# Products of two constants in front of 41 waiting steps of TensorE

### What is the reference?

```python
x = x + tanh(g_xattn[0]) * L0_xattn(layernorm(x), ctx, router, W_q, b_q, itok)  # top 2 of 64 sets, softmax, mix
x = x + tanh(g_ffn[0]) * L0_ffn(layernorm(x), ...)    # 32 experts, top 6, capacity 192, and a shared expert
x = x + tanh(g_xattn[1]) * L1_xattn(layernorm(x), ctx, ctx)   # 16 heads, causal, 64 keys
x = x + tanh(g_ffn[1]) * L1_ffn(layernorm(x), ...)    # 8 experts, top 2, and a shared expert
```

### What was edited?

41 steps called `rest` are put into TensorE's list, 34 in the first stage and 7 in the third. Each is a run of 1 to 14 products of the 128 x 128 identity with itself, in float32, written to 128 columns of a PSUM bank. Nothing reads them and they signal nothing (their count in the order is 0). Each waits for the load of the identity and, where given, for the step of ScalarE or VectorE that last read the bank. There are 138 such products in the first stage, 37 of them ahead of the first transpose, and 34 in the third. The order of the other steps and what they wait for stay as they were. In the diff the old lists are left out, which are the new ones without the words that begin with `rest`. A row of `RESTS` is the number of products, the bank, and the step of ScalarE and that of VectorE that are waited for.

```diff
+PE_1 = "rest.0 qbias rest.1 mean.0 rest.2 flip.0.0 mean.1 flip.0.1 query flip.0.2 flip.0.3 rest.3 flip.1.0 rest.4 flip.1.1 match.0 flip.1.2 flip.1.3 matcht.0 rest.5 match.1 rest.6 matcht.1 flip.2.0 rest.7 wturn.0 rest.8 mix.0.0 mix.0.1 mean.2 flip.2.1 rest.9 flip.2.2 flip.2.3 wturn.1 mix.0.2 mix.0.3 match.2 mix.1.0 mix.1.1 mean.3 matcht.2 mix.1.2 rest.10 flipb.0.0 rest.11 flipb.0.1 mix.1.3 rest.12 flipb.0.2 rest.13 wturn.2 flipb.0.3 rest.14 mix.2.0 route.0 rest.15 routet.0 mix.2.1 mix.2.2 flip.3.0 rest.16 flipb.1.0 mix.2.3 rest.17 flipb.1.1 rest.18 count.0 flipb.1.2 rest.19 flipb.1.3 rest.20 route.1 flip.3.1 flip.3.2 routet.1 rest.21 flip.3.3 rest.22 list.0 match.3 upp.0.0 matcht.3 count.1 gate.0.0 flipb.2.0 rest.23 flipb.2.1 rest.24 flipb.2.2 gate.0.1 upp.0.1 flipb.2.3 rest.25 route.2 down1.0.0 wturn.3 routet.2 rest.26 mix.3.0 mix.3.1 list.1 mix.3.2 mix.3.3 upp.1.0 rest.27 gate.1.0 down1.0.1 flipb.3.0 flipb.3.1 rest.28 count.2 flipb.3.2 rest.29 flipb.3.3 rest.30 route.3 upp.1.1 routet.3 upp.2.0 gate.1.1 list.2 down1.0.2 gate.2.0 rest.31 down1.1.0 count.3 down1.1.1 upp.2.1 gate.2.1 down1.0.3 down1.1.2 list.3 rest.32 down1.1.3 rest.33 down1.2.0 down1.2.1 down1.2.2 turn.0 down1.2.3"
...
+PE_3 = "rest.34 gates.0 upps.0 rest.35 gates.1 kflip.0 upps.1 rest.36 flip3.0.0 downs.0 flip3.0.1 downs.1 flip3.0.2 downs.2 flip3.0.3 downs.3 route1.0 up3.0.0 gate3.0.0 up3.0.1 routet1.0 aflip.0 gate3.0.1 gate3.0.2 up3.0.2 ascore.0 up3.0.3 gate3.0.3 count1.0 up3.0.4 gate3.0.4 pflip.0 gate3.0.5 av.0 down3.0.0 flip3.1.0 down3.0.1 kflip.1 flip3.1.1 down3.0.2 aflip.1 flip3.1.2 flip3.1.3 ascore.1 down3.0.3 gate3.1.0 up3.1.0 pflip.1 gate3.1.1 up3.1.1 up3.1.2 gate3.1.2 av.1 gate3.1.3 route1.1 up3.1.3 gate3.1.4 kflip.2 gate3.1.5 aflip.2 up3.1.4 ascore.2 routet1.1 down3.1.0 rest.37 pflip.2 down3.1.1 av.2 count1.1 down3.1.2 flip3.2.0 flip3.2.1 kflip.3 down3.1.3 aflip.3 flip3.2.2 flip3.2.3 ascore.3 route1.2 gate3.2.0 routet1.2 up3.2.0 gate3.2.1 pflip.3 up3.2.1 count1.2 gate3.2.2 av.3 up3.2.2 up3.2.3 gate3.2.3 gate3.2.4 flip3.3.0 flip3.3.1 up3.2.4 flip3.3.2 flip3.3.3 gate3.2.5 route1.3 down3.2.0 down3.2.1 down3.2.2 routet1.3 gate3.3.0 down3.2.3 up3.3.0 gate3.3.1 up3.3.1 up3.3.2 gate3.3.2 gate3.3.3 count1.3 up3.3.3 rest.38 gate3.3.4 gate3.3.5 up3.3.4 rest.39 down3.3.0 down3.3.1 down3.3.2 down3.3.3 rest.40 turnl1"
...
+RESTS = [
+    (14, 0, None, None),
+    (14, 0, None, None),
+    (9, 0, None, None),
+    (3, 2, None, None),
+    (3, 3, None, None),
+    (2, 4, None, None),
+    (2, 4, None, None),
+    (2, 5, None, None),
+    (2, 5, None, None),
+    (8, 6, ('msb',), None),
+    (2, 6, ('msb',), None),
+    (1, 6, ('msb',), None),
+    (14, 6, ('msb',), None),
+    (3, 6, ('msb',), None),
+    (1, 6, ('msb',), None),
+    (2, 6, ('msb',), None),
+    (4, 2, None, ('xadd', 1, 2)),
+    (2, 7, None, ('means', 3)),
+    (14, 7, None, ('means', 3)),
+    (5, 7, None, ('means', 3)),
+    (3, 7, None, ('means', 3)),
+    (5, 4, None, ('xadd', 2, 2)),
+    (3, 4, None, ('xadd', 2, 2)),
+    (3, 5, None, ('xadd', 2, 3)),
+    (3, 6, ('matchc', 3), None),
+    (2, 6, ('matchc', 3), None),
+    (1, 7, None, ('score', 3)),
+    (1, 1, None, ('mul', 0, 1)),
+    (4, 4, ('routec', 2), None),
+    (1, 0, None, ('accx', 0, 0)),
+    (2, 0, None, ('accx', 0, 0)),
+    (1, 6, ('routec', 3), None),
+    (1, 0, None, ('accx', 0, 2)),
+    (1, 0, None, ('accx', 0, 2)),
+    (3, 2, ('silu', 30), None),
+    (4, 2, ('silu', 30), None),
+    (14, 2, ('silu', 30), None),
+    (3, 6, ('routec1', 1), None),
+    (1, 5, ('pt', 3), None),
+    (5, 5, ('pt', 3), None),
+    (4, 5, ('pt', 3), None),
+]
...
-        PE = Order({}, PE_1, pe2, PE_3, pe4)
+        PE = Order(dict(rest=0), PE_1, pe2, PE_3, pe4)
...
-        pe_end1, pe_end2, pe_end3 = (Order({}, *t).total for t in ((PE_1,), (PE_1, pe2), (PE_1, pe2, PE_3)))
+        pe_end1, pe_end2, pe_end3 = (Order(dict(rest=0), *t).total for t in ((PE_1,), (PE_1, pe2), (PE_1, pe2, PE_3)))
...
-                if kind == "query":
+                if kind == "rest":
+                    n, bank, act_step, dve_step = RESTS[b]
+                    e.wait_ge(l_id, 16)
+                    if act_step:
+                        e.wait_ge(s_act, av(*act_step))
+                    if dve_step:
+                        e.wait_ge(s_dve, dv(*dve_step))
+                    for _ in range(n):
+                        e.matmul(PB[bank][:, 0:128], ident, ident, start=True, stop=True)
+                    continue
+                elif kind == "query":
                     e.wait_ge(l_qw, 32)
```

More of the change, by code:

```diff
@@ L55, in constants @@
     return c, l1
-PE_1 = "qbias mean.0 flip.0.0 mean.1 flip.0.1 query flip.0.2 flip.0.3 flip.1.0 flip.1.1 match.0 flip.1.2 flip.1.3 matcht.0 match.1 matcht.1 flip.2.0 wturn.0 mix.0.0 mix.0.1 mean.2 flip.2.1 flip.2.2 flip.2.3 wturn.1 mix.0.2 mix.0.3 match.2 mix.1.0 mix.1.1 mean.3 matcht.2 mix.1.2 flipb.0.0 flipb.0.1 mix.1.3 flipb.0.2 wturn.2 flipb.0.3 mix.2.0 route.0 routet.0 mix.2.1 mix.2.2 flip.3.0 flipb.1.0 mix.2.3 flipb.1.1 count.0 flipb.1.2 flipb.1.3 route.1 flip.3.1 flip.3.2 routet.1 flip.3.3 list.0 match.3 upp.0.0 matcht.3 count.1 gate.0.0 flipb.2.0 flipb.2.1 flipb.2.2 gate.0.1 upp.0.1 flipb.2.3 route.2 down1.0.0 wturn.3 routet.2 mix.3.0 mix.3.1 list.1 mix.3.2 mix.3.3 upp.1.0 gate.1.0 down1.0.1 flipb.3.0 flipb.3.1 count.2 flipb.3.2 flipb.3.3 route.3 upp.1.1 routet.3 upp.2.0 gate.1.1 list.2 down1.0.2 gate.2.0 down1.1.0 count.3 down1.1.1 upp.2.1 gate.2.1 down1.0.3 down1.1.2 list.3 down1.1.3 down1.2.0 down1.2.1 down1.2.2 turn.0 down1.2.3"
+PE_1 = "rest.0 qbias rest.1 mean.0 rest.2 flip.0.0 mean.1 flip.0.1 query flip.0.2 flip.0.3 rest.3 flip.1.0 rest.4 flip.1.1 match.0 flip.1.2 flip.1.3 matcht.0 rest.5 match.1 rest.6 matcht.1 flip.2.0 rest.7 wturn.0 rest.8 mix.0.0 mix.0.1 mean.2 flip.2.1 rest.9 flip.2.2 flip.2.3 wturn.1 mix.0.2 mix.0.3 match.2 mix.1.0 mix.1.1 mean.3 matcht.2 mix.1.2 rest.10 flipb.0.0 rest.11 flipb.0.1 mix.1.3 rest.12 flipb.0.2 rest.13 wturn.2 flipb.0.3 rest.14 mix.2.0 route.0 rest.15 routet.0 mix.2.1 mix.2.2 flip.3.0 rest.16 flipb.1.0 mix.2.3 rest.17 flipb.1.1 rest.18 count.0 flipb.1.2 rest.19 flipb.1.3 rest.20 route.1 flip.3.1 flip.3.2 routet.1 rest.21 flip.3.3 rest.22 list.0 match.3 upp.0.0 matcht.3 count.1 gate.0.0 flipb.2.0 rest.23 flipb.2.1 rest.24 flipb.2.2 gate.0.1 upp.0.1 flipb.2.3 rest.25 route.2 down1.0.0 wturn.3 routet.2 rest.26 mix.3.0 mix.3.1 list.1 mix.3.2 mix.3.3 upp.1.0 rest.27 gate.1.0 down1.0.1 flipb.3.0 flipb.3.1 rest.28 count.2 flipb.3.2 rest.29 flipb.3.3 rest.30 route.3 upp.1.1 routet.3 upp.2.0 gate.1.1 list.2 down1.0.2 gate.2.0 rest.31 down1.1.0 count.3 down1.1.1 upp.2.1 gate.2.1 down1.0.3 down1.1.2 list.3 rest.32 down1.1.3 rest.33 down1.2.0 down1.2.1 down1.2.2 turn.0 down1.2.3"
@@ L63 @@
 SP_1 = "acc2.1 acc2.0 hn.0.0 hn.0.1 acc2.2 acc2.3 hn.0.2 hn.1.0 hn.1.1 hn.2.0 hn.2.1 acc.3.0 acc.0.0 hn.3.0 hw.0 hn.0.3 hn.3.1 hn.2.2 hn.1.2 acc.0.1 hn.3.2 hn.1.3 hw.1 acc.3.1 hn.3.3 acc.3.2 acc.3.3 acc.0.2 hn.2.3 hw.3 hw.2 acc.1.0 acc.1.1 acc.0.3 acc.2.0 acc.2.1 acc.1.2 acc.1.3 acc.2.2 acc.2.3"
-PE_3 = "gates.0 upps.0 gates.1 kflip.0 upps.1 flip3.0.0 downs.0 flip3.0.1 downs.1 flip3.0.2 downs.2 flip3.0.3 downs.3 route1.0 up3.0.0 gate3.0.0 up3.0.1 routet1.0 aflip.0 gate3.0.1 gate3.0.2 up3.0.2 ascore.0 up3.0.3 gate3.0.3 count1.0 up3.0.4 gate3.0.4 pflip.0 gate3.0.5 av.0 down3.0.0 flip3.1.0 down3.0.1 kflip.1 flip3.1.1 down3.0.2 aflip.1 flip3.1.2 flip3.1.3 ascore.1 down3.0.3 gate3.1.0 up3.1.0 pflip.1 gate3.1.1 up3.1.1 up3.1.2 gate3.1.2 av.1 gate3.1.3 route1.1 up3.1.3 gate3.1.4 kflip.2 gate3.1.5 aflip.2 up3.1.4 ascore.2 routet1.1 down3.1.0 pflip.2 down3.1.1 av.2 count1.1 down3.1.2 flip3.2.0 flip3.2.1 kflip.3 down3.1.3 aflip.3 flip3.2.2 flip3.2.3 ascore.3 route1.2 gate3.2.0 routet1.2 up3.2.0 gate3.2.1 pflip.3 up3.2.1 count1.2 gate3.2.2 av.3 up3.2.2 up3.2.3 gate3.2.3 gate3.2.4 flip3.3.0 flip3.3.1 up3.2.4 flip3.3.2 flip3.3.3 gate3.2.5 route1.3 down3.2.0 down3.2.1 down3.2.2 routet1.3 gate3.3.0 down3.2.3 up3.3.0 gate3.3.1 up3.3.1 up3.3.2 gate3.3.2 gate3.3.3 count1.3 up3.3.3 gate3.3.4 gate3.3.5 up3.3.4 down3.3.0 down3.3.1 down3.3.2 down3.3.3 turnl1"
```

### What does the profiler show before the change?

One profiled execution on the slowest core, in us unless ns is written; L12 is line 12 of the kernel. 1 busy time (PEld: TensorE's weight loads), 2 busy tenths in 40 slices (PEclk: granted clock), 3 DMA queues, 4 the chain that ended last, 5 costly groups with the idle time before them and its releaser, 6 DMA issues.

```text
span 1164.6 us, 14445 instructions
## 1 busy us (share of the span) xinstructions
PE 1035.3 (89%) x4765; PEld 743.8 (64%) x4765; DVE 654.8 (56%) x1357; ACT 442.1 (38%) x609; POOL 318.9 (27%) x243
## 2 busy tenths in 40 slices
PE   1876899989989999996899999899589999999995
PEld 1533444478878888882576757565367777777773
DVE  3677778734434554443884468222366666666662
ACT  1434433033333443330344332210155555555552
POOL 0000000125535555541020022002124443434432
PEclk9977899999999999999899999899799999999998
DMA  9511003399999999956405121358523333333330
GB/s 321 185 57 61 19 21 111 133 322 268 285 294 263 266 261 275 266 101 188 147 10 108 39 36 11 45 208 297 218 46 63 59 64 67 54 69 69 60 64 9
DMA packets 57097, 158.35 MB, mean 136 GB/s; under 512 B 11795, under 2 KB 12307, under 8 KB 51616
## 3 DMA queue, kind: packets, MB, share of 16 engines
q1 hardware_dynamic: 32000, 90.11, 23.4%
q0 software_dynamic: 21056, 44.66, 20.1%
q10 hardware_dynamic: 3968, 22.66, 5.4%
HBM read 116.20 MB, written 45.80 MB: 139 GB/s over the span
## 4 chain that ended last, share of the span: by engine, by line
PE 56%; DVE 20%; DMA 11%; issue 5%; ACT 4%; DVEq 2%; POOL 2%; ACTq 1%; SPq 0%; POOLq 0%
PE pb L493 10%; DVE parts L956 8%; PE pb L351 8%; PE pb L353 7%; PE pb L352 7%; DMA big<-hn_rows,big 4%; PE pb L636 4%; PE pb L595 4%; PE pb L412 3%; DVE inner L968 2%; PE pb L444 2%; PE pb L358 2%; DVE big L964 2%; DVE big L956 2%; DVEq L1394 2%
## 5 line engine op out<-in xcount | busy, mean ns | idle before, releaser
L493 PE MATMUL pb<-big 128*128 128x192 f32 x1024 | 173.9, 329 | 7.4 <-DVE big L968 5.9
L493 PEld LDWEIGHTS pb<-big 128*128 128x128 f32 x1024 | 169.0, 191 | 13.9 <-issue 11.4
L956 DVE TENSOR_TENSOR parts<-w,parts 128x1408 fp32r<-128x1408 f32 x78 | 127.5, 1635 | 32.2 <-DVE big L956 20.7
L1473 POOL DMA_INDIRECT out<-big x39 | 92.0, 2359 | 174.9 <-ACT big L936 169.4
L351 PE MATMUL pb<-bigr 128*128 128x512 f32 (+2 forms) x320 | 131.0, 409 | 1.5 <-DVE big L960 0.9
L1430 POOL DMA_INDIRECT big<-hn_rows,big x64 | 61.8, 965 | 253.4 <-DVE big L964 226.7
L1446 POOL DMA_INDIRECT acc_rows<-big x64 | 93.9, 1467 | 124.1 <-ACT big L788 110.3
L351 PE MATMUL pb<-parts,turned 128*128 128x352 f32 x312 | 107.7, 345 | 21.3 <-DVE parts L956 20.8
L353 PE MATMUL pb<-bigr 128*128 128x512 f32 (+2 forms) x320 | 126.6, 396 | 0.0
L352 PE MATMUL pb<-bigr 128*128 128x512 f32 (+2 forms) x320 | 126.5, 395 | 0.0
L923 ACT ACTIVATE parts<-w 128x1408 fp32r x78 | 107.9, 1383 | 16.3 <-PE pb L353 10.4
(11 more groups left out here) (145 smaller groups left out, 1485.0 us busy)
## 6 DMA issues: line engine op xcount, KB each, us to landing
big<-in_we SPq DMA_DIRECT2D x32, 1024.0 KB, 8.5
rawr<-in_we SPq DMA_DIRECT2D x32, 512.0 KB, 5.2
w<-in_we ACTq DMA_DIRECT2D x1, 8704.0 KB, 33.0
hn_rows<-big SPq DMA_DIRECT2D x32, 256.0 KB, 2.5
big<-acc_rows SPq DMA_DIRECT2D x32, 256.0 KB, 4.1
acc_rows<-big SPq DMA_DIRECT2D x28, 256.0 KB, 2.7
w<-in_we ACTq DMA_DIRECT2D x1, 6528.0 KB, 27.7
big<-in_x SPq DMA_DIRECT2D x4, 1024.0 KB, 14.8
```

The source lines that it names most:

```text
L493: r = e.matmul(ps[:, m * CAP:(m + 1) * CAP], WR[b % 4][:, at_:at_ + 128], XT[b % 2][:, k, :], start=(k == 0), stop=(k == 3))
L956: e.tensor_tensor(out_, x, y, op).then_inc(s_dve, c.up())
L1473: e.indirect_dma_start(OUT, bass.IndirectOffsetOnAxis(ap=IDI[:, b:b + 1], axis=0), YS1[b % 3], None, compute_op=ALU.add, bounds_check=2047 ...
```

### What were the times without the change?

| | before |
|---|---|
| time, median of 3 runs | 1167.77 us (1166.39 to 1170.58) |
| the profiled execution: its own time, its span | 1166.44 us, 1164.6 us |
| TensorE matmul busy | 1035.3 us, 89% |
| VectorE, ScalarE, GpSimd busy | 654.8, 442.1, 318.9 us |
| mean granted TensorE clock | 0.962 of full speed |
| chain that ended last | TensorE 56%, VectorE 20%, DMA 11% |

### What was predicted before the run?

Bound, above all in the first stage, by the latency of every step as TensorE, VectorE and ScalarE hand work over, no engine full. 8 - 2 + 1 = 7 us less gave 1161 us, between 1150 and 1170 us.

### What happened to the run time?

Change in run time: -1.6%.

| | before | after |
|---|---|---|
| time, median | 1168.26 us (1166.39 to 1170.58) | 1147.97 us (1146.36 to 1152.37) |
| profiled execution: its own time, its span | 1166.44, 1164.6 us | 1146.67, 1144.9 us |
| mean granted TensorE clock | 0.962 | 0.976 |
| TensorE matmul busy | 1035.3 us (89%) | 1053.4 us (92%) |
| VectorE, ScalarE busy | 654.8, 442.1 us | 654.9, 442.0 us |

The ratio is 0.9843 (95% interval 0.9801 to 0.9886): 20 us less where 7 were forecast.

A forecast was written before the change was run, and what follows sets the result against it.

The forecast's parts named there:

- 6 us in the first stage: First stage: 8 us kept from the regained clock, less 2 us put on the path for the added products.
- nothing for the start: Start of the first stage: its 37 products fall into a wait for loads, with no term in the sum.
- The gross gain: First stage, 60 to 120 us: TensorE's work about 13 us shorter at 2.4 GHz; with 120 to 160 us, 16 us.
- a guess for 120 to 160 us: First stage, 120 to 160 us: the regained clock may hold another 3 us.
- the discount on it: First stage: of 16 us keep 10, VectorE partly taking over the chain, then 8, some gaps being longer than their fillers.
- The cost of the fillers: First stage behind the start: 101 products are 22 us, most fit in gaps, 2 us put on the path.
- The price of 0.22 us a filler: First stage: a product of this size takes 0.22 us, so the 101 behind the start are 22 us.
- The prediction's strongest way to the other side: Clock falls all the same, longest gaps only partly filled, and fillers delay steps: about 1172 us; chance of slower 0.12.
- The third stage's 1 us: Third stage: 14 products fill 3 us of a 10.4 us wait, may give back 0 to 2 us, counted 1 us.

### Why the forecast of 7 us less was right in kind and too small

The main cause of the measured 20 us: with the products (fillers) in its gaps TensorE runs at 2.4 GHz through the whole stretch of the first stage in which it had kept falling to 1.2 GHz (granted clock 1.00 from 60 to 160 us, where the kernel before has 0.66 to 0.91), and its work there is on the path. With the waits alone and no products the kernel took 1181.71 us and won nothing (ratio to the kernel before 1.0091); with only the 101 products behind the start of the first stage it took 1155.63 us (0.9886) and reached the second stage 15.9 us earlier. The forecast of 7 us was made of 6 us in the first stage, nothing for the start and 1 us in the third stage; the traces of before and after have 15.5 us, 3.4 us and nothing, and about 1 us more elsewhere, less than the second stage's own spread (its length, with its code unchanged, is 297 to 302 us in the eight traces).

**The gross gain came out at the right size, in part by luck.** The prediction counted the clock that was missing (a window's length times one less its granted clock) from 60 to 120 us, took the busy share of it, and with a guess for 120 to 160 us came to 16 us. From the first score product (step `match.0`) to the start of the second stage it was 187.1 us before and is 171.6 us, both with all products and with the 101 behind the start alone: 15.5 us. This is net of what the fillers cost, and about 1.8 us of it are the first score products themselves, which took 5.41 us before and 3.58 us after under a clock row of 1.00 and which the prediction did not count. The missing clock from 60 to 160 us was 20.8 us (5.2, 6.8, 5.2, 1.8 and 1.8) and is 0, which makes 0.75 us of time for each us of missing clock, or about 0.7 with the clock that the row missed in the score products. The kernel before says much the same by itself: a straight line of time over missing clock has a slope of 0.75 over its 19 executions on one chip (1165 to 1179 us, correlation 0.87) and of 0.69 over its 13 on another (correlation 0.85).

**The step that failed is the discount on it.** The prediction kept 8 of the 16 us, because VectorE is busy 65 to 85% there and would take over the chain and because long gaps would let the clock fall; less 2 us for the fillers' cost that is 6 us, where the runs show 15.5. The clock did not fall anywhere in the stretch. VectorE and ScalarE did take over: in the stretch from the first score product to the first `count`, TensorE's share of the chain went from about 34 of 65 us to 13 of 56 us. But the stretch still shrank by 9.4 us. The reading that fits is that the engines hand work back and forth, so that each step of TensorE that ends earlier also starts the next step of VectorE or ScalarE earlier; no run varied VectorE's work to test it.

**The cost of the fillers** was set at 2 us and cannot be read apart from the gain; net, the stretch won 15.5 us. The price of 0.22 us a filler came out near the measured 0.24 us by luck: it was read from transposes (one record each, four in 0.87 us at 39 us) that ran at 1.2 GHz, and eight of them take 1.91 us before and 1.04 us after, while a filler has two records. TensorE's gaps from 60 to 160 us were 19.4 us before and are 4.4 us after. The number is close to what those gaps take: with half the products behind the start the clock fell again (0.68 at 100 to 120 us) and the second stage began 9.5 us later than with all (in one trace, of the slowest of four executions), and with twice as many 13.6 us later, about half of the added work being on the path while the clock was up. The prediction's strongest way to the other side, a clock that falls although fillers are there, came in its first half only: with half the number the clock falls, but the kernel took 1156.9 us (ratio 0.9891), still faster than before and not the 1172 us feared.

**A gain was not seen at all: the start.** The prediction let the first 37 products fall into a wait for loads and had no term for them; the granted clock of the kernel before reads 1.00 up to 60 us, so it showed nothing to win. The query products (32 records in the trace) gave the lie to that row: 421 ns a record and one every 0.21 us before, 275 ns and one every 0.11 us after, in windows that both read 1.00. This is worth 3.4 us at the first score product, though the run of nine fillers in front of the first transpose holds that back (it starts at 30.2 us instead of 28.4, 0.7 us of which is a later load), and 3.0 us at the start of the second stage (212.6 us with all products, 215.6 us without those of the start). The Trainium skill, "TensorE: Matmul & The Clock Gate", section "What's actually happening", says that the throttled clock is the default and that activity releases it, and its section "Seeing it yourself" warns against trusting single clock events of a trace. This case agrees with both: under a row that says 1.00 the records follow each other at half the pace they have after.

Alone the start does not beat the kernel before. With the first 37 products and the 41 waits the kernel took 1172.38 us (ratio 1.0014): 4.8 us ahead at the scores, 1.8 us ahead at the second stage, with the clock having fallen again behind them (0.50 at 40 to 42 us, 0.85 at 160 to 180 us). Against the same kernel without any product (1181.71 us) it won 9 us.

**The third stage's 1 us was not seen.** The products behind its 10.4 us gap start at a granted clock of 0.50 with and without the fillers, and from the stage's first product to its last `count1` it is 258.7 us before and 258.4 us after. With its products alone the kernel took 1173.74 us (1.0046, 1.0009 to 1.0084), not told apart from the waits alone (1.0091, 1.0074 to 1.0108).

Open: why the 41 waits without products cost 0.9%. The mean granted clock of those executions is lower (0.95 against 0.96), which by 0.75 us per us of missing clock is an estimated 9 us of the 11; what in the waits lowers it was not tried. How much of that cost is left where the waits have products behind them is not known.

### What carries over to other kernels?

Where the granted clock is below 1 in a stretch that is a ping-pong between engines, count the missing clock (length times one less the clock) and expect some 0.7 of it as time if the gaps are filled, as here; a high busy share of the other engine (VectorE 65 to 85% here) was no reason to halve that. Fit the number of filler products to each gap: too few let the clock fall again, too many delay real work; at the start of the second stage half the number had lost 9.5 us of the 18.9 us won, twice the number 13.6 us. Put the waits in without the products as a control: here they alone cost 0.9%. Check the start of a kernel by the duration of products of known size, not by the clock row, and judge a filler together with what follows it.

### What did the runs show of the hardware that was not expected?

The clock fell in a stretch in which the profile shows no gap of TensorE at all. With twice the products, windows of the trace read (same columns):

```profile
152.00:154.00 2.00, 2.00 (x9) 0.76 (x7) 1.00 (x3) 1.40 (x3) 0.00 (x0) 1.00 0.00 0
154.00:156.00 2.00, 2.00 (x23) 1.96 (x23) 1.80 (x4) 0.29 (x1) 0.00 (x0) 1.00 0.69 262
156.00:158.00 2.00, 2.00 (x4) 0.58 (x3) 1.44 (x3) 0.00 (x0) 0.00 (x0) 0.62 0.00 0
158.00:160.00 2.00, 2.00 (x4) 0.65 (x3) 1.71 (x4) 0.00 (x0) 0.00 (x0) 0.50 0.00 0
```

TensorE is busy 2.00 of 2 us in each. Ahead of the fall stand, in the timeline of that kernel (start us, us, engine, line, what), transposes of 32 rows, products over 64 rows, and 24 products of one-hot rows with 64 columns:

```profile
150.70 0.43 PE L472 MATMUL pb<-big 32*128 32x32 f32 x4
151.06 0.71 PE L435 MATMUL pb<-big 128*128 128x128 f32 x4
151.70 1.98 PE L483 MATMUL pb<-big 64*128 64x512 f32 x4
153.61 2.23 PE L517 MATMUL pb<-hots 128*96 128x64 f32 x24
155.77 3.13 PE L483 MATMUL pb<-big 64*128 64x512 f32 x4
```

With the start's products alone the clock also fell among the same steps, in the 24 products at 155 us, there with a gap of 0.5 us ahead. In the kernel after the same steps at 140 to 148 us leave the clock at 1.00. So an engine that this profile shows as busy, with ends of products that are modelled, can still lose its clock; what the difference is was not tested.
